# Local attention layers on Trainium2: scores and values in 64x32 tiles of TensorE, bursts in two halves, and another order of the work

**Profiler page.** How to read it: one execution, slowest core, us unless ns; L and a number is a source line. 1 busy time by engine, 2 the same in 40 slices (tenths; PEclk the granted TensorE clock), 3 DMA queues, 4 the chain that set the end, 5 groups by cost and what they waited for, 6 DMA issues and landing times. The chain is left out here.

```text
span 936.1 us, 24390 instructions; the slowest of 8 cores (926.2 to 936.1 us)
## 1 busy us (share of the span) xinstructions
PE 826.1 (88%) x9472; PEld 583.2 (62%) x9472; DVE 751.5 (80%) x1557; ACT 610.4 (65%) x1105; POOL 468.4 (50%) x750
## 2 busy tenths in 40 slices
PE   3698888879999756998999899989998999999984
PEld 1326666646666633676777677767776776677763
DVE  6998889038888766889888988898889889988752
ACT  3847788856555214666787677767777877777740
POOL 3247245551110438675657556755665575557510
PEclk9999999989999969999999999999999999999995
DMA  6600000000000311122233224321442144112300
GB/s 186 170 2 2 2 2 3 2 1 1 1 1 2 113 45 46 47 52 66 66 121 100 60 63 136 95 64 49 136 105 55 48 143 107 47 47 58 81 1 18
DMA packets 38232, 54.88 MB, mean 59 GB/s; under 512 B 7648, under 2 KB 20446, under 8 KB 37342
## 3 DMA queue, kind: packets, MB, share of 16 engines
q1 hardware_dynamic: 31350, 42.76, 17.4%
q10 hardware_dynamic: 6760, 10.48, 3.4%
HBM read 21.42 MB, written 0.33 MB: 23 GB/s over the span
## 5 line engine op out<-in xcount | busy, mean ns | idle before, releaser
L1872 PE MATMUL PR<-Wqkv,XA 128*128 128x512 f32 x360 | 184.6, 623 | 9.3 <-ACT sqb L1689 7.7
L870 DVE TENSOR_REDUCE mxh<-pS 128x1 f32<-128x512 f32 x160 | 98.6, 681 | 11.4 <-PE pS L665 11.1
L1584 POOL TENSOR_TENSOR qc<-qc,t2q 128x512 f32<-128x512 f32 x60 | 76.0, 1286 | 54.1 <-DVE t2q L2137 54.0
L574 ACT ACTIVATE PT<-pE 128x512 f32<-128x512 f32 x160 | 83.1, 607 | 18.1 <-PE pE L678 17.9
L1872 PEld LDWEIGHTS PR<-Wqkv,XA 128*128 128x128 f32 x360 | 60.4, 194 | 53.1 <-issue 35.9
L1603 POOL TENSOR_TENSOR tn<-rr 128x33 f32<-128x33 f32 (+2 forms) x33 | 7.9, 239 | 155.3 <-DVE rr L138 155.3
L1584 POOL TENSOR_TENSOR kc<-kc,t2k 128x512 f32<-128x512 f32 x60 | 75.3, 1277 | 0.0
L1719 ACT ACTIVATE kT<-PS 64x512 f32<-64x512 f32 x120 | 70.7, 589 | 7.0 <-PE PS L1888 6.2
L1725 ACT ACTIVATE oT<-PR 128x512 f32<-128x512 f32 x60 | 35.8, 597 | 46.1 <-PE PR L1888 46.1
L1947 PE MATMUL PO<-V,TP 128*32 128x128 f32 x1920 | 64.8, 276 | 0.1
L1916 PE MATMUL PS<-kT,qT 128*32 128x128 f32 x1920 | 64.9, 276 | 0.0
(11 more groups left out here) (291 smaller groups left out, 2165.2 us busy)
## 6 DMA issues: line engine op xcount, KB each, us to landing
V<-V SPq DMA_DIRECT2D x180, 128.0 KB, 2.3
V<-V SPq DMA_DIRECT2D x120, 64.0 KB, 2.0
Wqkv<-in_L_ffn_Wqkv ACTq DMA_DIRECT2D x4, 1536.0 KB, 6.5
Wqkv<-in_L_ffn_Wqkv SPq DMA_DIRECT2D x2, 1536.0 KB, 8.9
Wo<-in_L_ffn_Wo ACTq DMA_DIRECT2D x4, 512.0 KB, 7.7
W<-in_L_ffn_W ACTq DMA_DIRECT2D x4, 341.0 KB
Wo<-in_L_ffn_Wo SPq DMA_DIRECT2D x2, 512.0 KB, 10.8
W<-in_L_ffn_W SPq DMA_DIRECT2D x2, 341.0 KB
```

Of the source, the lines that this page charges most:

```text
L574: act.activation(PT[:, (n * HEADS + h) % RING, 4 * part:4 * part + 4], pE[:, e % BANKS], ACT.Exp, scale=SCALE0).then_inc(s["exp_done"], 1)
L870: dve.tensor_reduce(mxh[:, h, a:a + 1], pS[:, j % BANKS, :], AX_X, ALU.max).then_inc(s["max_done"], 1)
L1584: ins = pool.tensor_tensor(dst, dst, halves(t2[:])[:, :, e, :], ALU.add)
L1872: pe.matmul(PR[:, h, :], tile(XA, n), Wqkv[:, l % 2, c:c + 512], start=True, stop=True)\
```

**Old kernel.**

| what | before |
|---|---|
| time, median of 3 runs (lowest to highest) | 939.34 us (937.41 to 960.2) |
| the profiled execution's own time, its span on the slowest core | 937.86 us, 936.1 us |
| spans of the cores of even number; of odd number | 933.3 to 936.1 us; 926.2 to 928.1 us |
| TensorE matmul busy in the span | 826.1 us (88%), 9472 records |
| VectorE, ScalarE, GpSimd busy | 751.5, 610.4, 468.4 us |
| mean granted clock of TensorE, core 4 | 0.970 |

**Reference program.**

```python
DIM, DEPTH, HEADS, DIM_HEAD, WINDOW, QK_SCALE = 128, 6, 16, 64, 32, 8.0

def local_attention(q, k, v):
    ...
    # bk2, bv2: each window of 32 sees itself and the window before it
    mask = (it < jb) | (it > jb + w) | (jb == -1)
    sim = jnp.einsum('bhwie,bhwje->bhwij', bq, bk2) * QK_SCALE
    sim = jnp.where(mask, -jnp.finfo(sim.dtype).max, sim)
    attn = jax.nn.softmax(sim, -1)
    out = jnp.einsum('bhwij,bhwje->bhwie', attn, bv2)

def attn_layer(x, Wqkv, qs, ksc, Wo):
    q, k, v = jnp.split(x @ Wqkv, 3, -1)
    q = l2norm(q) * qs
    k = l2norm(k) * ksc
    ...
    out = local_attention(q, k, v)
    return out @ Wo

def ffn_layer(x, g, bln, W1, b1, W2, b2):
    mu = x.mean(-1, keepdims=True)
    var = ((x - mu) ** 2).mean(-1, keepdims=True)
    xn = (x - mu) / jnp.sqrt(var + 1e-05) * g + bln
    a, gate = jnp.split(xn @ W1 + b1, 2, -1)
    return a * jax.nn.gelu(gate, approximate=False) @ W2 + b2

for i in range(DEPTH):
    x = attn_layer(shift_tokens(x), Wqkv[i], q_scale[i], k_scale[i], Wo[i]) + x
    x = ffn_layer(shift_tokens(x), ln_g[i], ln_b[i], W1[i], b1[i], W2[i], b2[i]) + x
```

**Patch.** Scores and values go to tiles of 64 rows and 32 columns, one head per product: 64 columns in place of 128, twice as many products, even heads in one PSUM bank and odd heads in the other. The zeros in `kT` and `V2` fall away. `scores` and `values` are issued in two halves of four chunks, with the next TensorE operation between them. The mask is laid down by eight narrow products in place of two wide ones. GpSimd adds the exponentials down from 64 to 16 a head before VectorE's last sum, and takes the root of the layer norm as one power, apart from the roots of q and k. The order of the pieces on all engines, and the order at the seam to the layers before, are new. Lines of the diff on the remaining reordering are left out.

```diff
                 opening("q")
+                opening("k")
                 turn_o(outs - 1)
-                opening("k")
                 pe.wait_ge(s["oT_kept"], outs)
...
-        kT = sb("kT", [P, 2, NCH, WINDOW + OWN * P])
-
-        V2 = sb("V2", [P, 2, WINS, 2, NCH, D1])
+        kT = sb("kT", [P, NCH, WINDOW + OWN * P])
...
-        PO, PT1 = ps("PO", [P, 512]), ps("PT1", [P, 512])
+        PO = ps("PO", [P, 2, 512])
...
+                def root_x(m):
+                    pool.wait_ge(s["x_kept"], i[m] + 1)
+                    ch.do(pool.tensor_scalar(vx[:], mv[:, i[m] % 2, 1:2], LN_EPS, None, ALU.add))
+                    pool.tensor_tensor(rx[:, i[m] % 2], vx[:], half[:], ALU.pow).then_inc(s["x_rooted"], 1)
...
+                def half_sums(n):
+                    for a in range(2):
+                        pool.wait_ge(*at("exp_done", i[n], a))
+                    if i[n] > 0:
+                        pool.wait_ge(s["summed_up"], i[n])
+                    e = heads(E[:])
+                    ch.do(pool.tensor_tensor(E32[:], e[:, :, 0:32], e[:, :, 32:64], ALU.add))
+                    pool.tensor_tensor(E16[:], E32[:, :, 0:16], E32[:, :, 16:32], ALU.add).then_inc(s["half_summed"], 1)
...
-                    for a in range(2):
-                        r = slice(D1 * a, D1 * a + D1)
-                        ins = act.activation(kT[r, a, 4 * h:4 * h + 4, WINDOW + P * u:WINDOW + P * u + P],
-                                             chunks(PS[r, h, :]), ACT.Copy)
-                    ins.then_inc(s["kT_kept"], 1)
+                    act.activation(kT[:, 4 * h:4 * h + 4, WINDOW + P * u:WINDOW + P * u + P],
+                                   chunks(PS[:, h, :]), ACT.Copy).then_inc(s["kT_kept"], 1)
...
-                def scores(n, g):
-                    first = n == 0 or steps[n - 1][0] < steps[n][0]
-                    u, v = steps[n][1] - plan.first, 0 if first else 1
-                    pe.wait_ge(*at("qT_kept", i[n], g))
-                    pe.wait_ge(*at("kT_kept", n, g))
-                    if in_PS[g] not in ([at("qT_kept", i[n], g)], [at("kT_kept", n, g)]):
-                        free(in_PS, g)
-                    pe.matmul(heads(PS[:, g, :]), identb[:], mask[:, v:v + 1, :].broadcast_to([P, HEADS // 2, D1]),
-                              start=True, stop=False, skip_group_check=True)
-                    for c in range(4 * g, 4 * g + 4):
+                def scores(n, half=None):
+                    if half != 1:
+                        begin_scores(n)
+                    u = steps[n][1] - plan.first
+                    for c in range(NCH if half is None else 4 * half + 4)[4 * (half or 0):]:
                         for w in range(WINS):
                             r, k = WINDOW * w, P * u + WINDOW * w
-                            mm = pe.matmul(PS[r:r + WINDOW, g, (c % 4) * P:(c % 4) * P + P], qT[:, c, r:r + WINDOW],
-                                           kT[:, :, c, k:k + D1], start=False, stop=(c % 4 == 3),
-                                           skip_group_check=True)
-                    mm.then_inc(s["s_ready"], 1)
-                    in_PS[g] = [at("z_ready", i[n], g)]
-
-                in_PT = []
+                            for a in range(2):
+                                mm = pe.matmul(PS[r:r + WINDOW, a, c * D1:c * D1 + D1], qT[rows_of(a), c, r:r + WINDOW],
+                                               kT[rows_of(a), c, k:k + D1], start=False, stop=(c == NCH - 1),
+                                               skip_group_check=True)
+                    if half != 0:
+                        mm.then_inc(s["s_ready"], 1)
+                    for g in range(2):
+                        in_PS[g] = [at("z_ready", i[n], g)]
+
+                def begin_scores(n):
+                    first = n == 0 or steps[n - 1][0] < steps[n][0]
+                    if n == 0:
+                        pe.wait_ge(s["zeroed"], 2)
+                    for g in range(2):
+                        pe.wait_ge(*at("qT_kept", i[n], g))
+                        pe.wait_ge(*at("kT_kept", n, g))
+                    for g in range(2):
+                        if in_PS[g] not in ([at("qT_kept", i[n], g)], [at("kT_kept", n, g)]):
+                            free(in_PS, g)
+                    for w in range(WINS):
+                        v = 0 if first and w == 0 else 1
+                        for a in range(2):
+                            pe.matmul(heads(PS[WINDOW * w:WINDOW * w + WINDOW, a, :]),
+                                      identb[rows_of(a), D1 * a:D1 * a + WINDOW],
+                                      mask[rows_of(a), v:v + 1, :].broadcast_to([D1, NCH, D1]),
+                                      start=True, stop=False, skip_group_check=True)
...
+                def values(n, half=None):
+                    if half != 1:
+                        pe.wait_ge(v2_in[i[n] % 2], 16 * V2_DMAS * (i[n] // 2 + 1))
+                        for g in range(2):
+                            pe.wait_ge(*at("p_kept", i[n], g))
+                    for c in range(NCH if half is None else 4 * half + 4)[4 * (half or 0):]:
                         for w in range(WINS):
                             r = WINDOW * w
-                            mm = pe.matmul(PO[r:r + WINDOW, (c % 4) * P:(c % 4) * P + P], TP[:, c, r:r + WINDOW],
-                                           V2[:, i[n] % 2, w, :, c, :], start=True, stop=True, skip_group_check=True)
-                    mm.then_inc(s["o_ready"], 1)
-                    in_PO.append(at("on_ready", i[n], g))
+                            for a in range(2):
+                                mm = pe.matmul(PO[r:r + WINDOW, a, c * D1:c * D1 + D1], TP[rows_of(a), c, r:r + WINDOW],
+                                               V2[rows_of(a), i[n] % 2, w, c, :], start=True, stop=True,
+                                               skip_group_check=True)
+                    if half != 0:
+                        mm.then_inc(s["o_ready"], 1)
+                    for a in range(2):
+                        in_PO[a] = [at("on_ready", i[n], a)]
...
-                def maxima(n, g):
-                    dve.wait_ge(*at("s_ready", i[n], g))
+                def maxima(n, a):
+                    dve.wait_ge(s["s_ready"], i[n] + 1)
                     if i[n] > 0:
-                        dve.wait_ge(*at("p_turned", i[n] - 1, g))
-                    q = slice(8 * g, 8 * g + 8)
-                    ch.do(dve.tensor_reduce(mx[:, q], heads(PS[:, g, :]), AX_X, ALU.max))
-                    dve.tensor_tensor(heads(bank(E, g)), heads(PS[:, g, :]), wide(mx[:, q]), ALU.subtract)\
+                        dve.wait_ge(s["half_summed"], i[n])
+                        for g in range(2):
+                            dve.wait_ge(*at("p_turned", i[n] - 1, g))
+                    q = slice(8 * a, 8 * a + 8)
+                    ch.do(dve.tensor_reduce(mx[:, q], heads(PS[:, a, :]), AX_X, ALU.max))
...
-                def add_up(n, g):
-                    dve.wait_ge(*at("exp_done", i[n], g))
-                    ch.mark(dve.tensor_reduce(den[:, 8 * g:8 * g + 8], heads(bank(E, g)), AX_X, ALU.add))
+                def add_up(n):
+                    dve.wait_ge(s["half_summed"], i[n] + 1)
+                    dve.tensor_reduce(den[:], E16[:], AX_X, ALU.add).then_inc(s["summed_up"], 1)
...
+                def divide(n, a):
+                    dve.wait_ge(s["o_ready"], i[n] + 1)
...
                 def first_part(n):
+                    if real(n):
+                        turn_k(n, 0)
+                    if whole(n - 1):
+                        turn_p(n - 1, 1)
+                        turn_p(n - 1, 0)
+                    if whole(n - 3):
+                        turn_xn(n - 3)
+                    if real(n):
+                        turn_k(n, 1)
                     if real(n + 1) and n + 1 > 0:
                         project_k(n + 1, 0)
                         project_k(n + 1, 1)
-                    if whole(n - 2):
-                        turn_xf(n - 2)
+                    if whole(n - 1):
+                        values(n - 1, 0)
                     if whole(n - 3):
                         gate(n - 3)
                     if whole(n - 1):
-                        values(n - 1, 0)
-                    if real(n + 1):
-                        project_v(n + 1, 0)
+                        values(n - 1, 1)
                     if real(n):
-                        turn_k(n, 1)
+                        project_v(n, 0)
+                        project_v(n, 1)
+                    if whole(n - 2):
+                        output(n - 2)
+                    if whole(n - 3):
+                        linear(n - 3)
                     if whole(n):
                         scores(n, 0)
-                    if whole(n - 3):
-                        linear(n - 3)
-                    if whole(n - 1):
-                        values(n - 1, 1)
```

(174 more changed lines are left out.)

311 lines of the change are left out of this document (86 added, 225 removed).

**Predicted.** The prediction took TensorE to bound the local attention layers. From 939 us it took off 19 for bursts, 8 for masks and 2 for VectorE's sums, and added 8 for new waits: 918 us, range 892 to 960.

**After the run.** New time over old: 1.0475, so slower.

The change made the kernel slower. It took 982.6 us (median of 4, 979.66 to 986.78), and the ratio to the kernel before is 1.0475, with a 95% interval from 1.0402 to 1.0547. Run again beside the last experiment it took 983.42 us, ratio 1.049 (1.0469 to 1.0511). Beside it, before took 937.66 us.

What follows compares the result with a forecast made beforehand.

Steps and rivals of the forecast that it cites:

- New waits, charged at 8 us: Local attention layers: scores, maxima and divisions now wait for both halves, which adds 8 us.
- The gain of TensorE, booked at 19 us for bursts and 8 us for masks: Score and value bursts: 120 x 0.16 = 19 us saved; eight narrow mask products for two wide: 30 x 0.25 = 8 us.
- What bounds the kernel: Local attention layers: TensorE sets the pace, busy 97.50 of 100 us; only less or shorter TensorE work moves the end.
- The mechanism of the bursts: Scores and values: records double to 64 a half burst, columns halve, eight tiles stream at once; bursts shorten from 1.01 us.
- 0.85 us a burst: Score and value half bursts: streaming alone gives about 0.5 us; half that benefit and more taken as lost, leaving 0.85 us.
- The strongest way to the other side: Bursts: records with weight loads no faster than every 22 ns, half burst 1.6 us, about 1003 us; slower overall had 0.18.
- That is slack, not path: Sums of exponentials: about 30 us of VectorE busy time saved, paid by two GpSimd additions, earning only some 2 us.

Runs made afterwards that it cites:

- the last experiment: Changed kernel with GpSimd's first addition of the exponentials held back until VectorE has scaled x, on cores of even number: 975.47 us, ratio 1.0403 to the kernel before.

**Why the prediction was wrong.**

The prediction said 918 us, within 892 to 960, and faster. The kernel took 982.6 us. The main cause is the new order, in which TensorE and VectorE wait for each other once a step. Over the 29 steps between the first and last mask product, core 4 took 529.0 us before and 567.8 us after. TensorE's waits in them rose from 20.6 to 65.3 us, and all the rest of its time fell only from 508.4 to 502.5 us. The waits for the normalised x alone rose from 3.1 to 22.7 us in all, VectorE's waits for the scores from 2.4 to 46.6 us. Moving the layer norm and one copy forward, with no work left out, brought the changed kernel from about 983 to 958.9 us. That accounts for 24 of the 45 us by runs; 7 to 8 of them could be had by holding back one GpSimd addition that slows VectorE's scaling of x.

- **New waits, charged at 8 us, are the step that failed.** They measured 44.7 us in the 29 steps. They were sized without laying the new order of the two engines side by side. All scores of a step now have to be done before VectorE's first maximum; then VectorE goes through maxima, statistics, rotation and scaling in its fixed order before TensorE may turn x.
- **The gain of TensorE, booked at 19 us for bursts and 8 us for masks, failed too.** The terms came true by themselves: in a plain step the bursts take 0.79 to 0.86 us each and not 1.01, 22 us over 30 steps, and the masks give 12 us. But outside its waits TensorE became only 5.9 us shorter over the 29 steps. The operations around the bursts grew: a product of the feed-forward part from 0.67 to 0.77 us, a turn of the attention's output from 0.50 to 0.59. The prediction counted changes between tile shapes in the bursts and not in their neighbours. How much of this is drain of the array before the many new waits stays open.
- **What bounds the kernel** was read rightly for before: TensorE, busy for 97.5 of 100 us. It did not hold after, where TensorE is busy for 89.3 of 100 us.
- **The mechanism of the bursts** held: twice the records, each half as wide, finish sooner. That 0.85 us a burst was so near to the 0.79 to 0.86 measured is in part luck, as it was a guess between 0.5 and 1.01.
- **The strongest way to the other side** was that a record with its weight load could not follow another in less than 22 ns. They follow in 0.79 us / 64 = 12.3 ns. The time came out on that side by another road. Its sum was wrong as well: 64 records at 22 ns are 1.41 us and not 1.6, which by the same steps gives 979 us and not 1003; that this is near the measured time is chance.
- **"That is slack, not path"**, said of GpSimd's two additions, was wrong. With those additions held back until VectorE had scaled x, and everything else as in the changed kernel, it took 975.5 us, 7 to 8 us less. The scaling, 1006 ns on average, fell to 277. A 0.7 us loss on an instruction of 0.3 us stood in the ring, once a step.
- **The supply of instructions** was not thought of as a stop inside a burst. Such stops in the scores cost TensorE 12.6 us on core 4, and before had none. Splitting the products in the kernel before, tile shape and order kept, brought four of them and 3.9 us.

What stays open: the two moves leave the kernel 21 us slower than before. In its trace the 29 steps are 17.3 us longer than before's: 23.2 us more of waits, 13.6 us of them stops with nothing to wait for, and again 5.9 us less of all else. The turns of q waiting for VectorE's subtraction make another 9 us. No run took these away. That the stops are late instructions rests on two things: each of the 11 in the changed kernel's scores and of the five with split products ended 2.3 to 3.0 us after a packet of the instruction queue, and splitting the products of the kernel before, which doubles their instructions, brought them. No run changed the supply by itself.

**What to carry to other kernels.**

Where an engine is busy for 97% of a stretch, a cheaper form of its work pays only if the order that it forces keeps every wait off, and if the operations beside it stay as short; here 34 us of shorter bursts and masks left 5.9 us. Lay the two longest engines' orders side by side and follow the ring (who needs whom, once a step) before counting the saving. Work moved to an engine with time to spare can still land on another engine's short instruction: look at what runs beside it, and not only at shares. Count instructions when products shrink, and look for stops inside bursts, which no dependency explains. Judge a step time by all steps and not by the shortest: 17.70 us looked faster than before's 17.87, while 29 steps were 17.3 us slower.

**What the runs showed of the hardware that was not expected.**

- VectorE's scaling of 128x128 elements took 277 ns alone and a median of 1174 ns while GpSimd added 128x512 elements; it took on nearly all of GpSimd's 1269 ns. In the same way VectorE's 128x32 maximum (L2190), which starts while GpSimd adds to k, took 1096 ns, where its like of 128x33 before took 183. Not every instruction is held up: VectorE's sum of squares (L2163, 128x1024 elements, from SBUF like the others) took 1.20 us beside GpSimd's addition to k, as it did before. The Trainium skill ("SBUF — State Buffer", section "SBUF: two separate sides") says that GpSimd and VectorE, the latter only for instructions in a two-port fast mode or with two inputs from SBUF, share one pair of ports as an exclusive lock, held for a whole instruction, while the other blocks. The trace agrees as far as it goes: the scaling grows from 277 to 1174 ns, no more than GpSimd's instruction is long, and the sum of squares is not held up. In which mode each instruction ran, no run here shows.
- 64x32 tiles with 64 columns of float32 follow each other every 12.3 ns, weight load included, for 64 records. The Trainium skill ("TensorE: Matmul & The Clock Gate", section "Back-to-back issue gap") has a floor of about 25 ns between the starts of isolated small products. Products in separate tiles come closer in this trace, and its 12.3 ns decide here.
- Bursts of 64 records stopped for up to 2.8 us, and every stop in the scores ended 2.3 to 3.0 us after a 16 KB packet of the instruction queue. The Trainium skill ("Runtime: NRT & Kernel Launch", section "Instruction fetch mechanics") calls the cost of crossing a block mostly hidden; in these bursts the stops come to 12.6 us in all, if they are late instructions, which no run shows by itself.
- A wait of TensorE can cost again behind it. After the stop of 2.8 us the granted clock was 0.50 for some 3 us, and a projection took 2.63 us in place of 1.98; after the stop of 2.23 us it did not fall. Where additions of GpSimd were held back, three waits of 1.7 to 1.9 us were followed by projections of 2.5 to 3.3 us.
